# Second attention: score units of query tiles (0, 1), (2), (3), and the value products of a pair in one block

**Trace summary.** The page is one execution under the profiler, slowest core; times in us unless marked ns, Lnnn a source line. Parts: engine busy times, 40 slices in busy tenths (PEclk is TensorE's granted clock), DMA queues, the critical chain, the costliest instruction groups (busy, mean ns, idle before and its releaser), DMA issues. The chain is left out here.

```text
span 764.5 us, 13267 instructions
## 1 busy us (share of the span) xinstructions
PE 701.0 (92%) x4400; PEld 427.5 (56%) x4400; DVE 550.3 (72%) x1102; ACT 455.9 (60%) x957; POOL 80.1 (10%) x93
## 2 busy tenths in 40 slices
PE   3898999899999998579999999999999999999894
PEld 1454555445454544346666667665676656766573
DVE  5788888888888876447777674786757867577673
ACT  2276777777677675236667664576545666366531
POOL 4501000000100001010111110011001111010210
PEclk9999999999999999879999999999999999999997
DMA  8000000000000000000000000000000000000001
GB/s 255 0 1 0 1 1 1 1 0 0 0 0 1 1 1 1 0 2 1 1 1 2 1 1 1 2 1 0 0 0 0 0 1 1 1 1 2 2 15 42
DMA packets 8193, 6.55 MB, mean 9 GB/s; under 512 B 1232, under 2 KB 7632, under 8 KB 8016
## 3 DMA queue, kind: packets, MB, share of 16 engines
q1 hardware_dynamic: 7568, 5.85, 2.4%
q10 hardware_dynamic: 576, 0.07, 0.1%
HBM read 4.87 MB, written 1.05 MB: 8 GB/s over the span
## 5 line engine op out<-in xcount | busy, mean ns | idle before, releaser
L1373 ACT ACTIVATE probs<-ps,neg_max_b 128x128 f32<-128x128 f32 (+3 forms) x256 | 132.7, 524 | 109.8 <-DVE neg_max_b L1223 109.6
L715 DVE TENSOR_REDUCE neg_max<-ps 128x1 f32<-128x512 f32 x256 | 168.0, 687 | 40.1 <-PE ps L549 37.5
L861 ACT ACTIVATE probs<-ps 128x1024 f32<-128x1024 f32 x128 | 130.6, 1024 | 57.2 <-PE ps L568 56.1
L1223 DVE TENSOR_REDUCE neg_max_b<-ps 128x2 f32<-128x256 f32 (+3 forms) x128 | 105.2, 822 | 45.4 <-PE ps L1029 44.5
L549 PE MATMUL ps<-stack,q_stack 128*128 128x512 f32 x256 | 118.4, 470 | 16.0 <-DVE neg_max L715 9.3
L568 PE MATMUL ps<-q_stack,stack 128*128 128x512 f32 x256 | 103.3, 410 | 2.5 <-ACT q_stack L851 1.9
L549 PEld LDWEIGHTS ps<-stack,q_stack 128*128 128x128 f32 x256 | 50.2, 197 | 88.7 <-DVE neg_max L715 62.4
L1026 PE MATMUL ps<-stack 64*128 64x128 f32 (+3 forms) x768 | 93.7, 349 | 1.8 <-DVE stack L1212 1.8
L1054 PE MATMUL ps<-ident,probs 128*128 128x128 f32 x640 | 93.0, 276 | 1.7 <-ACT probs L1380 0.7
L1076 PE MATMUL ps<-probs,v_b 128*64 128x256 f32 (+3 forms) x512 | 89.9, 451 | 0.0
L1054 PEld LDWEIGHTS ps<-ident,probs 128*128 128x128 f32 x640 | 71.2, 140 | 31.4 <-ACT probs L1380 23.6
(11 more groups left out here) (132 smaller groups left out, 861.4 us busy)
## 6 DMA issues: line engine op xcount, KB each, us to landing
v_b<-in_wb SPq DMA_DIRECT2D x1, 1536.0 KB, 8.0
x_res<-in_x SPq DMA_DIRECT2D x4, 256.0 KB, 3.9
out<-x_res SPq DMA_DIRECT2D x4, 256.0 KB, 2.3
bvb<-in_bvb SPq DMA_DIRECT2D x1, 512.0 KB, 6.9
wob<-in_wob SPq DMA_DIRECT2D x1, 512.0 KB, 7.4
probs<-in_wka SPq DMA_DIRECT2D x1, 256.0 KB, 3.4
probs<-in_wqa SPq DMA_DIRECT2D x1, 256.0 KB, 3.6
ident<-in_ident ACTq DMA_DIRECT2D x1, 64.0 KB, 3.0
```

Of the source, the lines that this page charges most:

```text
L715: dve.tensor_reduce(c.neg_max[:, j, qt:qt + 1], ps[:, n % 2, :], AX_X, ALU.max, negate=True)\
L861: act.activation(probs(g, n // 2)[:, col:col + 2 * S].rearrange("p (k n) -> p k n", k=2), ps[:, at:at + 2, :], ACT.Exp, scale=SCALE_A).the ...
L1223: dve.tensor_reduce(c.neg_max_b[:, 2 * p:2 * p + 2, i], ps[:, at:at + 2, 0:(i + 1) * P], AX_X, ALU.max, negate=True).then_inc(c.s_max, 1)
L1373: act.activation(p_at(p, a)[:, ROW_AT[i]:ROW_AT[i] + w], ps[:, 2 * (i % 2) + a, 0:w], ACT.Exp, bias=c.neg_max_b[:, h, i:i + 1], accum_out= ...
```

**Timings so far.**

| | before |
|---|---|
| time, median of 3 runs | 768.0 us (766.63 to 769.19) |
| span of the profiled execution | 764.5 us |
| TensorE busy | 701.0 us (92%) |
| VectorE busy | 550.3 us (72%) |
| ScalarE busy | 455.9 us (60%) |
| window 540 to 640 us (second attention) | TensorE 98.73, VectorE 69.14, ScalarE 59.68 us busy, granted clock 1.00 |

**Task.**

```python
scores = jnp.einsum('bhqd,bhkd->bhqk', Q, K) / math.sqrt(HEAD_DIM)
mask = jnp.where(row[None, :] > row[:, None], -jnp.inf, 0.0)
scores = scores + mask
m = jnp.max(scores, axis=-1, keepdims=True)
z = jnp.exp(scores - m)
S = z / (jnp.sum(z, axis=-1, keepdims=True) + ghost)
A = jnp.einsum('bhqk,bhkd->bhqd', S, V)
```

**Modification.**

- Query tiles 0 and 1 share a bank per head: tile 0 in columns 0 to 127, tile 1 in columns 128 to 383. They are one score unit with one signal. Its mask is a matmul of 384 columns (mask, zeros, mask) put in front of the scores. The other two tiles keep their form. The units use the two pairs of banks in turn.
- The value products of the four key tiles are issued one behind another, after the scores of query tile 2; before, they stood in three places of the step.
- The orders on TensorE, VectorE and ScalarE are changed to go with it: both first maxima at the front, turn (1, 0) ahead of the last scores, turns (1, 1) and (1, 2) behind the turned reciprocals, ScalarE's second exponentials ahead of its first copy, VectorE's copy (1, 1) behind the last maximum.

```diff
@@ constants, memory, split_later_weights
+ROW_UNITS = [(0, 1), (2,), (3,)]
...
-    c.causal_bf = c.sb("causal_bf", [P, P], BF16)
+    c.causal_bf = c.sb("causal_bf", [P, 3 * P], BF16)
...
-    pool.tensor_copy(c.causal_bf[:], c.causal[:]).then_inc(c.wb_scaled, 1)
-    pool.wait_ge(c.wb_scaled, 4)
+    for n in (0, 2):
+        pool.tensor_copy(c.causal_bf[:, n * P:(n + 1) * P], c.causal[:]).then_inc(c.wb_scaled, 1)
+    pool.memset(c.causal_bf[:, P:2 * P], 0.0).then_inc(c.wb_scaled, 1)
+    pool.wait_ge(c.wb_scaled, 6)
@@ -966,7 +969,8 @@
 
 def attention_b(c, out):
     nc, ps = c.nc, c.ps
-    SCORES = PAIRS * TILES
+    SCORES = PAIRS * len(ROW_UNITS)
+    MAXIMA = PAIRS * TILES
     mix = Mixing(c, 1)
     before, last = Mixing(c, 0), B - 1
     flat = c.probs[:].rearrange("p s n -> p (s n)")
@@ -991,6 +995,15 @@
 
     def unit_bank(a, u):
         return 4 + (3 * a + u) % 2
+
+    def slot(p, u):
+        return 2 * ((len(ROW_UNITS) * p + u) % 2)
+
+    def unit_of(i):
+        return max(i - 1, 0)
+
+    def unit_start(i):
+        return P if i == 1 else 0
 
     VALUE_STEPS = (0, 1, 3, 4)
 
@@ -1011,29 +1024,37 @@
                 three_passes(pe, ps[:, bank, :], (c.wb_hi[:, col:col + P], c.wb_lo[:, col:col + P]),
                              (c.xn_hi[:], c.xn_lo[:])).then_inc(done, 1)
 
-            def scores(b, p, i):
-
-
-                w = (i + 1) * P
-                q = slice(i * P, (i + 1) * P)
-                if i == 0:
+            def scores(b, p, u):
+
+                if u == 0:
                     pe.wait_ge(c.qb_lo, nth(b, PAIRS, p + 1))
                     pe.wait_ge(c.kb_lo, nth(b, PAIRS, p + 1))
-                pe.wait_ge(c.s_exp, nth(b, 2 * SCORES, 8 * p + 2 * i - 2))
-                for q_part, k_part in ((0, 2), (1, 2), (0, 3)):
+                pe.wait_ge(c.s_exp, nth(b, 2 * MAXIMA, 8 * p + (-2, 0, 4)[u]))
+                rows_in_unit = ROW_UNITS[u]
+                masks_first = len(rows_in_unit) == 2
+                if masks_first:
                     for a in range(2):
-                        rows = slice(HD_B * a, HD_B * (a + 1))
-                        pe.matmul(ps[:, 2 * (i % 2) + a, 0:w], part(p, q_part)[rows, q], part(p, k_part)[rows, 0:w],
-                                  start=(q_part, k_part) == (0, 2), stop=False)
-                for a in range(2):
-                    mm = pe.matmul(ps[:, 2 * (i % 2) + a, i * P:w], c.ident_bf[:], c.causal_bf[:],
-                                   start=False, stop=True)
+                        pe.matmul(ps[:, slot(p, u) + a, 0:3 * P], c.ident_bf[:], c.causal_bf[:],
+                                  start=True, stop=False)
+                for i in rows_in_unit:
+                    at, w = unit_start(i), (i + 1) * P
+                    for q_part, k_part in ((0, 2), (1, 2), (0, 3)):
+                        for a in range(2):
+                            rows = slice(HD_B * a, HD_B * (a + 1))
+                            mm = pe.matmul(ps[:, slot(p, u) + a, at:at + w], part(p, q_part)[rows, i * P:(i + 1) * P],
+                                           part(p, k_part)[rows, 0:w],
+                                           start=not masks_first and (q_part, k_part) == (0, 2),
+                                           stop=masks_first and i == rows_in_unit[-1] and (q_part, k_part) == (0, 3))
+                if not masks_first:
+                    for a in range(2):
+                        mm = pe.matmul(ps[:, slot(p, u) + a, i * P:w], c.ident_bf[:], c.causal_bf[:, 0:P],
+                                       start=False, stop=True)
                 mm.then_inc(c.s_ps, 1)
 
             def turn(b, p, a, u):
 
                 if u == 0:
-                    pe.wait_ge(c.s_exp, nth(b, 2 * SCORES, 8 * p + 7 + a))
+                    pe.wait_ge(c.s_exp, nth(b, 2 * MAXIMA, 8 * p + 7 + a))
                 if a == 0 and u < 2:
 
                     if p in VALUE_STEPS:
@@ -1123,7 +1144,8 @@
                 if own:
                     scores(b, p, 1)
                 if values:
-                    times_values(b, p - 2, 0)
+                    for kt in range(TILES):
+                        times_values(b, p - 2, kt)
                 if turns:
                     turn(b, p - 1, 0, 2)
                 if following:
@@ -1132,29 +1154,22 @@
                 if ahead:
                     pe.wait_ge(c.xn_lo_ok, B + b + 2)
                     project(p + 1, 0, 7, c.qb_ps)
+                if turns:
+                    turn(b, p - 1, 1, 0)
 
                 if own:
                     scores(b, p, 2)
-                if turns:
-                    turn(b, p - 1, 1, 0)
-                    turn(b, p - 1, 1, 1)
-                if values:
-                    times_values(b, p - 2, 1)
-                if ahead:
-                    pe.wait_ge(c.qb_lo, nth(b, PAIRS, p + 2))
-                    project(p + 1, 1, 7, c.kb_ps)
-
-                if own:
-                    scores(b, p, 3)
                 if values and not ahead:
                     if own:
                         pe.wait_ge(c.kb_lo, nth(b, PAIRS, min(p + 2, PAIRS)))
                     turn_reciprocals(b, p - 2)
                 if turns:
+                    turn(b, p - 1, 1, 1)
+                if ahead:
+                    pe.wait_ge(c.qb_lo, nth(b, PAIRS, p + 2))
+                    project(p + 1, 1, 7, c.kb_ps)
+                if turns:
                     turn(b, p - 1, 1, 2)
-                if values:
-                    times_values(b, p - 2, 2)
-                    times_values(b, p - 2, 3)
                 if ahead:
                     pe.wait_ge(c.kb_lo, nth(b, PAIRS, p + 2))
                     turn_reciprocals(b, p - 2)
@@ -1215,12 +1230,12 @@
                                          op0=ALU.add, op1=ALU.subtract).then_inc(done, 1)
 
             def maxima(b, p, i):
-                n = TILES * p + i
-                at = 2 * (i % 2)
-                dve.wait_ge(c.s_ps, nth(b, SCORES, n + 1))
+                u = unit_of(i)
+                at, col = slot(p, u), unit_start(i)
+                dve.wait_ge(c.s_ps, nth(b, SCORES, len(ROW_UNITS) * p + u + 1))
                 if i == 0:
-                    dve.wait_ge(c.s_exp, nth(b, 2 * SCORES, 8 * (p - 7)))
-                dve.tensor_reduce(c.neg_max_b[:, 2 * p:2 * p + 2, i], ps[:, at:at + 2, 0:(i + 1) * P], AX_X,
+                    dve.wait_ge(c.s_exp, nth(b, 2 * MAXIMA, 8 * (p - 7)))
+                dve.tensor_reduce(c.neg_max_b[:, 2 * p:2 * p + 2, i], ps[:, at:at + 2, col:col + (i + 1) * P], AX_X,
                                   ALU.max, negate=True).then_inc(c.s_max, 1)
 
             def copy_turned(b, p, a, u):
@@ -1232,7 +1247,7 @@
             def reciprocals(b, p):
 
                 heads = slice((2 * p) % HEADS, (2 * p) % HEADS + 2)
-                dve.wait_ge(c.s_exp, nth(b, 2 * SCORES, 8 * p + 8))
+                dve.wait_ge(c.s_exp, nth(b, 2 * MAXIMA, 8 * p + 8))
                 dve.wait_ge(c.wide_ok, nth(b, PAIRS, p))
                 dve.tensor_tensor(c.den_b[:], c.sum_b[:, heads, :],
                                   c.ghost[:, heads].rearrange("p (a b) -> p a b", b=1)
@@ -1274,6 +1289,7 @@
 
                 if own:
                     maxima(b, p, 0)
+                    maxima(b, p, 1)
                 if own if p >= 3 else prev:
                     finish(b, p - 3)
                 if following:
@@ -1284,27 +1300,25 @@
                     input_low(b + 1)
 
                 if own:
-                    maxima(b, p, 1)
+                    maxima(b, p, 2)
                 if turns:
-                    copy_turned(b, p - 1, 0, 2)
                     reciprocals(b, p - 1)
                 if more and p + 2 == PAIRS:
                     dve.wait_ge(c.f_added, B)
                     ln_statistics(c, dve, 2, b + 1)
-
-                if own:
-                    maxima(b, p, 2)
+                if turns:
+                    copy_turned(b, p - 1, 0, 2)
                 if following:
                     low(b, p + 1, 1, c.kb_hi, c.kb_lo)
                 if ahead:
                     low(b, p + 1, 0, c.qb_hi, c.qb_lo)
+
+                if own:
+                    maxima(b, p, 3)
                 if turns:
                     copy_turned(b, p - 1, 1, 1)
-
                 if ahead:
                     low(b, p + 1, 1, c.kb_hi, c.kb_lo)
-                if own:
-                    maxima(b, p, 3)
                 if turns:
                     copy_turned(b, p - 1, 1, 2)
                 if more and p + 2 == PAIRS:
@@ -1358,19 +1372,20 @@
         def _(act):
             def high(b, p, which, ps_ready, done, bank=7):
                 act.wait_ge(ps_ready, nth(b, PAIRS, p + 1))
-                act.wait_ge(c.s_ps, nth(b, SCORES, TILES * (p - 1)))
+                act.wait_ge(c.s_ps, nth(b, SCORES, len(ROW_UNITS) * (p - 1)))
                 act.activation(part(p, 2 * which), ps[:, bank, :], ACT.Identity,
```

(11 more changed lines are left out.)

**Forecast.** The prediction took TensorE to bound the second attention. From 768 us it took off 16 for removed work and added 14 for waits, giving 766 us, 8 times in 10 between 757 and 774.

**Effect.** The kernel now needs 0.6% more time.

| | before | after |
|---|---|---|
| time, median of 5 runs | 768.69 us (766.63 to 770.61) | 772.76 us (768.93 to 774.23) |
| ratio | | 1.006, 95% interval 1.0035 to 1.0086 |
| span of the profiled execution | 764.5 us | 770.6 us |
| TensorE busy | 701.0 us | 697.9 us |
| VectorE busy | 550.3 us | 551.3 us |

The account below looks back on a forecast made before the run.

Parts of the forecast that it names:

- TensorE bounds the stage; only its issue time and waits put in front of it count.: Second attention: TensorE works without a gap in the value step shown, while VectorE and ScalarE wait for it.
- Three value blocks as one save 0.34 us a step.: Value products on TensorE: 0.23 us belongs to each block, 0.17 counted as real, so one block saves 0.34 a step.
- Merging query tiles 0 and 1 saves another 0.15 us.: Scores on TensorE: one unit fewer saves its entry and a 0.28 us mask pair, against wider front masks; net 0.15, estimated.
- the sum of the savings: Value block and merged score unit together on TensorE: 0.5 us in each of 32 steps, 16 us.
- 0.2 us lost at the reciprocals.: Turned reciprocals waiting for the key projection's bank: 0.2 us lost in about 10 steps without value projections, 2 us.
- 0.7 us lost in 18 steps with value projections or output products, 12 us.: Wait for copy (1,1) behind VectorE's 1.23 us maximum: 0.7 us lost in some 18 steps, 12 us.
- The sum, 16 us off and 14 on.: Whole kernel: 768 us less 16 of TensorE savings plus 14 of added waits gives 766 us.
- the two terms of waits: Added waits: 2 us at the turned reciprocals and 12 us in steps with value projections or output products.

Follow-up runs that it names:

- the first four experiments: Changed kernel with value products in three places, 777.0 us; kernel before with value block alone, 777.84; changed kernel with turn (1, 1) early, 765.64, or short last maximum, 769.44.

**Why the prediction missed the direction.**

The prediction gave 766 us, slightly faster; the kernel took 772.76 us where it had taken 768.69. The main cause of the slowdown is waits that the new order of the turns brings. A turn (a, u) transposes group u of the probabilities of head a of a pair of heads, and copy (a, u) empties the bank it fills. Turn (1, 1) and its copy now stand right ahead of the value projections, which need the bank, and the turned reciprocals stand right behind the low part of k, which VectorE has to read out of theirs. In a step with value projections TensorE waits 0.83 us (0.60 and 0.23) and has 0.51 less to do, so the step went from 11.96 to 12.28 us. With turn (1, 1) and its copy put back early, and the value block and the merged score unit kept, the step took 11.92 us and the kernel 765.64 us.

- **TensorE bounds the stage; only its issue time and waits put in front of it count.** Right. TensorE's busy time fell by 3.1 us and the kernel became slower all the same, by waits ahead of matmuls; VectorE was busy 551.3 us for 550.3 and ScalarE 452.8 for 455.9.
- **Three value blocks as one save 0.34 us a step.** Right, 0.31 measured: blocks of 1.01, 0.80 and 0.80 us became one of 2.30, so 0.15 for each entry that went. The Trainium skill, "TensorEngine Tiling (Array Packing)", section "Key Properties", says that a change of tiling mode drains TensorE. The trace agrees in so far as adjacent value products, alike in shape, pay their start once; no run here takes the mode alone.
- **Merging query tiles 0 and 1 saves another 0.15 us.** The unit itself saved only 0.03 (1.34 became 1.31). The twelve score matmuls cost 0.89 us for 0.48 and 0.55, 0.14 less, and the mask pair of 384 columns costs 0.42 for 0.10 and 0.21, 0.11 more. The prediction had taken a mask pair at its duration, 0.28, where it costs 0.09 to 0.22 from start to start, and the 0.15 was an estimate that no row carried. Ahead of the unit the front mask saves about 0.1 more where a projection or four transposes stand there (0.23 us to the mask for 0.33 to the scores, 0.49 for 0.58). Other hand-overs, which the prediction did not count, gave some 0.1 a step as well, so the sum of the savings came out: 0.42 us a step were saved without value projections (10.36 became 9.94 once the wait was gone) and 0.51 with them, against 0.5 forecast.
- **0.2 us lost at the reciprocals.** Right for the steps without value projections or output products: 0.23, as they fell from 10.17 to 9.94 us with turn (1, 1) ahead of the reciprocals. Not seen was step 7 of the first three batches, which waits 1.24 us there, since its key projection comes last and no value products cover the low part any more. Step 0 behind it became 1.0 us shorter, so the two together take 24.5 to 24.8 us where they took 25.1.
- **0.7 us lost in 18 steps with value projections or output products, 12 us.** This is the step that failed, in size: TensorE lost 0.83 a step, 15 us. Its reason was only half of it as well. The prediction named VectorE's maximum of 1.23 us ahead of copy (1, 1). With that maximum alone cut to half its columns the step fell only from 12.28 to 12.15 us, since VectorE then waited for turn (1, 1) itself. With turn (1, 1) alone put ahead of the reciprocals it stayed at 12.28; with both it fell to 11.75, and the kernel to 758.54 us.
- **Step 1 of the first batch was not in the sum.** It has no value products yet to cover ScalarE's first copy, now behind the second exponentials, nor turned reciprocals ahead of the value projections. It waits 1.35 us for that copy and 1.35 for VectorE's copy (1, 1), where it had waited 0.71 and 0.64, and grew by 1.14 us (10.65 to 11.79). With the value products of the changed kernel back in three places the wait for ScalarE's first copy came 31 times, 15.5 us in all, and the kernel took 777.0 us.
- **The sum, 16 us off and 14 on.** A forecast of 2 us as the difference of two terms at least seven times its size could not carry a direction. The savings came out as 15 us; the two terms of waits came out as 17 for 14, and had 1.1 us beside them in the first batch. That turns 2 us faster into about 3 slower.

The account of the two profiled executions, by the starts of the steps: the changed kernel is 0.27 us ahead at the first step of the second attention, 1.54 behind at the next, 3.26 behind at the second batch, 4.44 behind at the last step of the last batch and 6.1 behind at the end. The 1.81 of the first step and 1.4 of the last stretch go with a lower granted clock (last section); orders and waits are the other 2.9. The terms come near it: 17 times 0.60, 26 times 0.23, three times 1.24 and twice 1.35 are some 23 us of new waits; some 5 us of old ones are gone (3.4 of them ahead of query projections, for ScalarE's copy of the reciprocals), and 15 are saved, which leaves about 3. How much of the difference of the medians, 4.1 us, the clock holds was not separated: it differs from run to run in both kernels. At the same mean clock, 0.986, one execution of each spans 764.5 and 767.1 us, 2.6 apart. At 0.977 to 0.979 the changed kernel took 772.4 and 772.8 us and the kernel before, timed beside the first four experiments, 764.7 to 769.0, so the mean clock does not hold the difference by itself.

**What to carry to other kernels.**

An instruction that stands between a producer's work and the reuse of its bank is worth what it covers. Before filler is gathered into one block, list for each place that it leaves the round trip it had hidden: here turn to copy to projection, and high part to low part to reciprocals. When two chains end close to each other, shortening the one that the profile names can give little: here they ended 0.14 us apart, and the one alone gave 0.13 us a step, the other alone nothing, both 0.53. Try both together before either is called the cause.

**What the runs showed of the hardware.**

The granted clock fell in one kernel and not in another over the same instructions. In the first step of the second attention, 338.5 to 346 us (columns: us, then busy us and instructions of TensorE, its weight loads, VectorE, ScalarE and GpSimd, granted clock, DMA share, GB/s), the kernel before:

```profile
338.50:346.00 7.50, 6.30 (x43) 3.83 (x42) 4.64 (x7) 4.42 (x15) 0.00 (x0) 1.00 0.01 2
```

The changed kernel there, and from 730 to 736 us:

```profile
338.50:346.00 7.50, 7.06 (x28) 4.01 (x25) 3.79 (x6) 4.11 (x14) 0.00 (x0) 0.54 0.00 0
...
730.00:736.00 6.00, 5.63 (x25) 2.40 (x25) 4.15 (x16) 1.20 (x2) 2.08 (x2) 0.72 0.00 0
```

The kernel with the value block alone, whose first step has the very instructions of before, since there are no value products in it yet:

```profile
338.50:346.00 7.50, 6.51 (x31) 3.52 (x29) 3.18 (x5) 3.86 (x13) 0.00 (x0) 0.55 0.01 2
```

A clock of 0.54 to 0.55 is near the lower of the two levels, 1.2 GHz of 2.4. That step took 7.90 us before and 10.09 with the value block alone. TensorE had idled 1.8 us right before it, in all three kernels, and its clock had been 0.76 from 330 to 337 us, where it was busy 3.4 to 3.6 of the 7 us. From 731 us on the changed kernel took 3.12 us for the eight value matmuls of key tile 0 and 1 that had taken 1.72, after an idle time of 1.6 us where it had been 1.1. The Trainium skill, "TensorE: Matmul & The Clock Gate", section "What's actually happening", says that the number of matmuls at the low clock when a kernel starts is run-variable for the same kernel. The first step, though it lies in mid-kernel, is like it: the same instructions in two kernels that differ only behind it, 1.00 in one execution and 0.55 in the other.

A pair of mask matmuls of 384 bfloat16 columns is 0.42 us from its start to the start of the scores, where a pair of 128 columns is 0.09 to 0.22 to whatever came next. Putting the masks ahead of the scores doesn't make them free, though about 0.1 us comes back in the hand-over from a projection or from four transposes.
